# A two-layer attention and mixture tower on eight cores: the order of the engines' step tables

**Profile.** One profiled execution on the slowest core, in us unless ns is written; L12 is line 12 of the kernel. 1 busy time (PEld: TensorE's weight loads), 2 busy tenths in 40 slices (PEclk: granted clock), 3 DMA queues, 4 the chain that ended last, 5 costly groups with the idle time before them and its releaser, 6 DMA issues.

```text
span 264.3 us, 5438 instructions; the slowest of 8 cores (262.7 to 264.3 us)
## 1 busy us (share of the span) xinstructions
PE 252.5 (96%) x1868; PEld 125.6 (48%) x1868; DVE 213.7 (81%) x555; ACT 152.5 (58%) x217; POOL 134.8 (51%) x258
## 2 busy tenths in 40 slices
...
GB/s 116 257 101 100 131 14 2 62 63 60 33 33 1 2 107 14 59 63 2 0 62 60 30 96 2 3 0 2 2 0 3 2 0 2 20 2 18 3 22 20
DMA packets 12040, 10.37 MB, mean 39 GB/s; under 512 B 4398, under 2 KB 11246, under 8 KB 11886
## 3 DMA queue, kind: packets, MB, share of 16 engines
...
HBM read 3.12 MB, written 0.52 MB: 14 GB/s over the span
## 4 chain that ended last, share of the span: by engine, by line
PE 74%; DVE 16%; issue 4%; ACT 2%; POOL 2%; DMA 1%; DVEq 0%; ACTq 0%
PE c_bank L1660 20%; PE g_bank L1467 20%; PE m_bank L1467 11%; PE s_bank L1644 11%; PE s_bank L1492 3%; PE s_bank L1467 2%; DVE shift L1251 2%; PE c_bank L1492 2%; DMA bn_col<-bn_pack 1%; DVE part_sum L1279 1%; DVE hid_lo L1293 1%; DVE ln_stats L1181 1%; DVE y_tmp L1326 1%; ACT probs L947 1%; DVE o_tmp L1411 1%
## 5 line engine op out<-in xcount | busy, mean ns | idle before, releaser
L947 ACT ACTIVATE probs<-s_bank,exp_scale 128x1024 f32<-128x1024 f32 x64 | 71.1, 1111 | 32.6 <-PE s_bank L1644 30.6
L1251 DVE TENSOR_REDUCE shift<-m_bank 128x2 f16<-128x1020 f32 x60 | 73.2, 1221 | 20.2 <-PE m_bank L1467 19.7
L1660 PE MATMUL c_bank<-probs,xn 128*64 128x512 f32 (+1 forms) x256 | 64.7, 609 | 0.0
L814 POOL TENSOR_TENSOR z_all<-z_whole,z_all 128x512 f16<-128x512 f32 x16 | 18.4, 1161 | 37.3 <-ACT z_whole L912 37.3
L796 POOL TENSOR_TENSOR ln_r<-ln_var,minus_half 128x4 f32<-128x4 f32 x16 | 16.9, 1058 | 36.0 <-DVE ln_var L1186 36.0
L1660 PEld LDWEIGHTS c_bank<-probs,xn 128*64 128x64 f32 (+1 forms) x256 | 14.6, 135 | 28.1 <-issue 26.6
L1644 PE MATMUL s_bank<-q_both,k_twice 64*128 64x512 f16 x128 | 24.8, 383 | 0.5 <-ACT probs L947 0.4
L1644 PE MATMUL s_bank<-q_shift,k_one 64*128 64x512 f16 x128 | 24.3, 376 | 0.0
L1467 PE MATMUL m_bank<-k_twice,q_both 64*128 64x510 f16 x112 | 21.6, 382 | 0.5 <-DVE shift L1251 0.4
L820 POOL TENSOR_TENSOR y_tmp<-y_tmp 128x256 f32<-128x256 f32 x14 | 10.5, 750 | 19.0 <-DVE y_tmp L1326 19.0
L874 ACT ACTIVATE xt<-g_bank 128x512 f16<-128x512 f16 (+1 forms) x14 | 10.0, 716 | 14.8 <-PE g_bank L1563 7.5
...
## 6 DMA issues: line engine op xcount, KB each, us to landing
...
```

Of the source, the lines that this page charges most:

```text
L814: g.tensor_tensor(z_all[:, k, 1, :], z_whole[k % 2][:], z_all[:, k, 0, :], ALU.subtract).then_inc(heads_lo_in.sem, 1)
L947: a.activation(probs[m % PROBS][:], s_pair[:], ACT.Exp, scale=exp_scale[:, of:of + 1]).then_inc(probs_ready.sem, 1)
L1251: v.tensor_reduce(to, max_banks(b, m)[:, :, 0:T], axis=AX, op=ALU.max, negate=True).then_inc(max_ready.sem, 1)
L1660: last = t_.matmul(c_bank[s * D:(s + 1) * D, :], xn1[b % 2][0:keys, j, :], probs[q % PROBS][0:keys, s, :], start=j == 0, stop=j == NB - 1, ...
```

**Old kernel.**

| | before |
|---|---|
| median of 3 runs | 266.01 us (265.85 to 266.06) |
| profiled execution, slowest core's span | 264.3 us |
| spans of the 8 cores | 262.7 to 264.3 us |
| granted TensorE clock, mean of a core | 0.993 to 0.998 of full speed |
| TensorE matmul busy | 252.5 us (96%) |
| VectorE busy | 213.7 us (81%) |
| ScalarE busy | 152.5 us (58%) |
| GpSimd busy | 134.8 us (51%) |
| chain that ended last, by engine | PE 74%, DVE 16%, issue 4% |

**Reference program.**

```python
h = tok(x)                                  # sign(x) convolved (3 taps, 128 -> 64) with sign(kernel), batch norm
h = h + attn0(layernorm(h))                 # 8 heads, softmax over all keys, contexts of x itself, VO per head
h = h + ffn0(layernorm(h))                  # gelu hidden 256, softmax gate, best one of 8 experts
h = h + attn1(layernorm(h))                 # relu(q k^T) causal, divided by the row number, one head
h = h + ffn1(layernorm(h))                  # router, 2 best of 6 experts of three layers, softmax of the two

# attn0
q = einsum('btd,hrd->bhtr', x, Q); k = einsum('bud,hrd->bhur', x, K)
attn = softmax(einsum('bhtr,bhur->bhtu', q, k) / sqrt(64))
out = einsum('bhtd,hde->bte', einsum('bhtu,bud->bhtd', attn, x), VO)
```

**Change tried.** The tables of all five engines (TensorE, VectorE, ScalarE, GpSimd, SyncE) are given in another order. The order was found by local search in a model fed with durations of the trace. No step is added or taken away and no function is changed; steps written `what@b` are now written `what@b.0`, which reads the same. Since TensorE's table hands out the PSUM banks, some steps also get another bank. The core of the diff:

```diff
@@ the step tables @@
 PE_STEPS = """
-warm@0.27 xq@0 warm@0.2 spread_bn@0 conv@0 warm@0.4 turn_heads@0 warm@0.36 turn_head_peaks@0 warm@0.20 spread_heads@0
-xq@1 warm@0.12 conv@1 warm@0.12 xt1@0 warm@0.22 z@0.0 z@0.1 warm@0.10 z@0.2 max@0.0 max@0.1 warm@1.12 turn_wo@0
-warm@1.6 max@0.2 z@0.3 warm@1.5 max@0.3 warm@1.14 max@0.4 warm@1.24 shift@0.0 warm@1.4 max@0.5 xq@2 fold_model@0
-warm@1.9 max@0.6 scores@0.0 max@0.7 scores@0.1 ctx@0.0 scores@0.2 ctx@0.1 shift@0.1 max@0.8 scores@0.3 ctx@0.2 xt1@1
...
-max@3.15 ctx@3.8 ctx@3.9 scores@3.11 shift@3.3 lg@1.0 xt2@2 ctx@3.10 ctx@3.11 scores@3.12 lg@1.1 lg@1.2 lg@1.3 hid@2
-scores@3.13 ctx@3.12 e1@0.0 av@1 gate@2 scores@3.14 y@2.0 y@2.1 scores@3.15 ctx@3.13 ctx@3.14 ctx@3.15 y@2.2 e1@0.1
-vo@3.0 sums@3.0 vo@3.1 y@2.3 vo@3.2 vo@3.3 xt4@1 e1@0.2 e2@0.0 rh@1 e2@0.2 e1@1.0 e1@1.1 o@0.0 rl@1 o@0.1 xt2@3 o@0.2
-hid@3 e2@1.0 o@0.3 warm@2.20 gate@3 y@3.0 xt3@2 y@3.1 zl@2 y@3.2 y@3.3 e1@1.2 lg@2.0 lg@2.1 lg@2.2 lg@2.3 e2@1.2 vl@2
-o@1.0 av@2 xt3@3 warm@2.7 zl@3 vl@3 o@1.1 o@1.2 lg@3.0 lg@3.1 lg@3.2 warm@2.4 xt4@2 o@1.3 rh@2 e1@2.0 e1@2.1 lg@3.3
-rl@2 e1@2.2 av@3 e2@2.0 e2@2.2 warm@2.12 o@2.0 o@2.1 o@2.2 xt4@3 o@2.3 rh@3 e1@3.0 e1@3.1 e1@3.2 rl@3 e2@3.0 e2@3.2
-ol@3.0 ol@3.1 ol@3.2 osum@3.1
+warm@0.27 xq@0.0 warm@0.2 conv@0.0 spread_bn@0.0 warm@0.4 turn_heads@0.0 warm@0.36 turn_head_peaks@0.0 warm@0.20
+xq@1.0 spread_heads@0.0 warm@0.12 warm@0.12 xt1@0.0 conv@1.0 warm@0.22 z@0.0 z@0.1 warm@0.10 z@0.2 max@0.0 z@0.3
+max@0.1 warm@1.12 warm@1.6 max@0.2 warm@1.5 max@0.3 warm@1.14 max@0.4 warm@1.24 shift@0.0 warm@1.4 max@0.5 warm@1.9
+scores@0.0 max@0.6 xq@2.0 turn_wo@0.0 scores@0.1 max@0.7 fold_model@0.0 ctx@0.0 shift@0.1 scores@0.2 max@0.8 ctx@0.1
...
+shift@3.3 xt2@2.0 lg@1.0 ctx@3.10 ctx@3.11 scores@3.12 lg@1.1 lg@1.2 lg@1.3 hid@2.0 e1@0.0 scores@3.13 ctx@3.12 av@1.0
+gate@2.0 y@2.0 scores@3.14 y@2.1 scores@3.15 ctx@3.13 ctx@3.14 ctx@3.15 y@2.2 vo@3.0 sums@3.0 vo@3.1 y@2.3 vo@3.2
+vo@3.3 e1@0.1 e1@0.2 xt4@1.0 e2@0.0 rh@1.0 e1@1.0 e2@0.2 warm@2.20 warm@2.7 o@0.0 e1@1.1 xt3@2.0 rl@1.0 xt2@3.0
+hid@3.0 o@0.1 o@0.2 zl@2.0 vl@2.0 o@0.3 warm@2.4 gate@3.0 y@3.0 lg@2.0 y@3.1 lg@2.1 lg@2.2 lg@2.3 y@3.2 y@3.3 e2@1.0
+av@2.0 e1@1.2 e2@1.2 o@1.0 xt3@3.0 o@1.1 zl@3.0 xt4@2.0 vl@3.0 o@1.2 rh@2.0 lg@3.0 lg@3.1 lg@3.2 e1@2.0 lg@3.3 rl@2.0
+o@1.3 e1@2.1 av@3.0 e1@2.2 e2@2.0 e2@2.2 warm@2.12 o@2.0 o@2.1 xt4@3.0 o@2.2 rh@3.0 e1@3.0 e1@3.1 o@2.3 e2@3.0 rl@3.0
+e1@3.2 ol@3.0 e2@3.2 ol@3.1 ol@3.2 osum@3.1
 """
 DVE_STEPS = """
-clear@0 signs@0 bn_pair@0 kernel_signs@0 heads_first@0 conv@0 moments1@0 heads_peak@0 heads_tops@0 centre1@0 parts1@0
-heads_split@0.0 conv@1 heads_split@0.1 moments1@1 max@0.0 max@0.1 max@0.2 max@0.3 max@0.4 wo_turned@0 centre1@1
-max@0.5 shift_row@0 max@0.6 weight_peaks@0 max@0.7 parts1@1 max@0.8 max@0.9 max@0.10 weight_tops@0 max@0.11
-weight_scales@0 max@0.12 max@0.13 max@0.14 max@0.15 max@1.0 max@1.1 max@1.2 max@1.3 max@1.4 max@1.5 max@1.6 max@1.7
...
-gate_end@2 centre4@1 y@2.0 y@2.1 route_end@0 parts4@1 y@2.2 sums@3.0 vo@3.0 vo@3.1 y@2.3 vo@3.2 vo@3.3 moments3@2
-moments2@3 centre3@2 centre2@3 o@0.0 parts2@3 rl@1 o@0.1 route@1 o@0.2 hid@3 parts3@2 gate@3 o@0.3 gate_end@3 y@3.0
-y@3.1 zl@2 y@3.2 y@3.3 lg@2.0 lg@2.1 moments3@3 lg@2.2 lg@2.3 route_end@1 centre3@3 parts3@3 o@1.0 av@2 moments4@2
...
+clear@0.0 signs@0.0 kernel_signs@0.0 bn_pair@0.0 heads_first@0.0 conv@0.0 moments1@0.0 centre1@0.0 heads_peak@0.0
+heads_tops@0.0 parts1@0.0 heads_split@0.0 conv@1.0 heads_split@0.1 moments1@1.0 centre1@1.0 max@0.0 max@0.1 max@0.2
+max@0.3 max@0.4 shift_row@0.0 max@0.5 max@0.6 wo_turned@0.0 max@0.7 parts1@1.0 max@0.8 weight_peaks@0.0 max@0.9
+weight_tops@0.0 max@0.10 max@0.11 weight_scales@0.0 max@0.12 max@0.13 max@0.14 max@0.15 max@1.0 max@1.1 max@1.2
...
+route_end@0.0 gate@2.0 moments4@1.0 gate_end@2.0 centre4@1.0 y@2.0 parts4@1.0 y@2.1 y@2.2 sums@3.0 vo@3.0 vo@3.1 y@2.3
+vo@3.2 vo@3.3 moments3@2.0 centre3@2.0 moments2@3.0 centre2@3.0 parts3@2.0 parts2@3.0 o@0.0 rl@1.0 route@1.0 hid@3.0
+o@0.1 o@0.2 gate@3.0 zl@2.0 gate_end@3.0 y@3.0 o@0.3 lg@2.0 y@3.1 y@3.2 lg@2.1 lg@2.2 lg@2.3 y@3.3 moments3@3.0 av@2.0
...
 """
 ACT_STEPS = """
-xq@0 bn_rows@0 xq@1 xt1@0 z@0.0 z@0.1 z@0.2 z_whole@0.0 z_whole@0.1 stack@0.0 z@0.3 z_whole@0.2 z_whole@0.3 shift@0.0
-exp@0.0 xq@2 exp@0.1 exp@0.2 shift@0.1 exp@0.3 xt1@1 exp@0.4 exp@0.5 context@0.0 exp@0.6 z@1.0 shift@0.2 z_whole@1.0
...
+xq@0.0 bn_rows@0.0 xq@1.0 xt1@0.0 z@0.0 z@0.1 z_whole@0.0 z_whole@0.1 z@0.2 z_whole@0.2 stack@0.0 z@0.3 z_whole@0.3
+shift@0.0 exp@0.0 xq@2.0 exp@0.1 shift@0.1 exp@0.2 exp@0.3 xt1@1.0 exp@0.4 context@0.0 exp@0.5 z@1.0 z@1.1 z_whole@1.0
...
 """
 POOL_STEPS = """
-signs@1 root1@0 z_low@0.0 z_low@0.1 signs@2 root1@1 z_low@0.2 z_low@0.3 consts@0 z_low@1.0 z_low@1.1 split_rows@0
...
+root1@0.0 signs@1.0 z_low@0.0 z_low@0.1 z_low@0.2 signs@2.0 z_low@0.3 root1@1.0 consts@0.0 z_low@1.0 z_low@1.1
...
 """
 SP_STEPS = """
-stack@0.0 stack@0.1 stack@0.2 stack@0.3 shift@0.1 sums@0.0 shift@0.2 stack@1.0 shift@0.3 sums@0.1 stack@1.1 sums@0.2
...
+stack@0.0 stack@0.1 stack@0.2 stack@0.3 shift@0.1 shift@0.2 stack@1.0 shift@0.3 sums@0.0 sums@0.1 stack@1.1 shift@1.0
...
 """
```

More of the change, by code:

```diff
@@ L95 @@
 PE_STEPS = """
-warm@0.27 xq@0 warm@0.2 spread_bn@0 conv@0 warm@0.4 turn_heads@0 warm@0.36 turn_head_peaks@0 warm@0.20 spread_heads@0
-xq@1 warm@0.12 conv@1 warm@0.12 xt1@0 warm@0.22 z@0.0 z@0.1 warm@0.10 z@0.2 max@0.0 max@0.1 warm@1.12 turn_wo@0
-warm@1.6 max@0.2 z@0.3 warm@1.5 max@0.3 warm@1.14 max@0.4 warm@1.24 shift@0.0 warm@1.4 max@0.5 xq@2 fold_model@0
-warm@1.9 max@0.6 scores@0.0 max@0.7 scores@0.1 ctx@0.0 scores@0.2 ctx@0.1 shift@0.1 max@0.8 scores@0.3 ctx@0.2 xt1@1
-max@0.9 scores@0.4 ctx@0.3 max@0.10 turn_weight_peaks@0 scores@0.5 z@1.0 max@0.11 spread_weights@0 scores@0.6 ctx@0.4
@@ L101 @@
[L101 to L115, removed]
@@ L116 @@
-vo@2.1 max@3.10 scores@3.4 rh@0 vo@2.2 scores@3.5 max@3.11 ctx@3.2 ctx@3.3 shift@3.2 scores@3.6 max@3.12 ctx@3.4
-ctx@3.5 max@3.13 scores@3.7 xt3@1 vo@2.3 max@3.14 scores@3.8 zl@1 vl@1 rl@0 scores@3.9 ctx@3.6 ctx@3.7 scores@3.10
-max@3.15 ctx@3.8 ctx@3.9 scores@3.11 shift@3.3 lg@1.0 xt2@2 ctx@3.10 ctx@3.11 scores@3.12 lg@1.1 lg@1.2 lg@1.3 hid@2
-scores@3.13 ctx@3.12 e1@0.0 av@1 gate@2 scores@3.14 y@2.0 y@2.1 scores@3.15 ctx@3.13 ctx@3.14 ctx@3.15 y@2.2 e1@0.1
-vo@3.0 sums@3.0 vo@3.1 y@2.3 vo@3.2 vo@3.3 xt4@1 e1@0.2 e2@0.0 rh@1 e2@0.2 e1@1.0 e1@1.1 o@0.0 rl@1 o@0.1 xt2@3 o@0.2
@@ new lines @@
+max@0.1 warm@1.12 warm@1.6 max@0.2 warm@1.5 max@0.3 warm@1.14 max@0.4 warm@1.24 shift@0.0 warm@1.4 max@0.5 warm@1.9
+scores@0.0 max@0.6 xq@2.0 turn_wo@0.0 scores@0.1 max@0.7 fold_model@0.0 ctx@0.0 shift@0.1 scores@0.2 max@0.8 ctx@0.1
+scores@0.3 xt1@1.0 ctx@0.2 scores@0.4 max@0.9 ctx@0.3 turn_weight_peaks@0.0 scores@0.5 max@0.10 z@1.0 z@1.1
+spread_weights@0.0 max@0.11 scores@0.6 ctx@0.4 shift@0.2 ctx@0.5 scores@0.7 max@0.12 z@1.2 z@1.3 scores@0.8 max@0.13
+ctx@0.6 scores@0.9 max@0.14 ctx@0.7 max@0.15 scores@0.10 ctx@0.8 max@1.0 shift@0.3 scores@0.11 max@1.1 ctx@0.9
@@ new lines @@
+scores@0.12 max@1.2 ctx@0.10 scores@0.13 max@1.3 ctx@0.11 scores@0.14 max@1.4 shift@1.0 ctx@0.12 scores@0.15 max@1.5
+ctx@0.13 ctx@0.14 max@1.6 scores@1.0 ctx@0.15 max@1.7 scores@1.1 ctx@1.0 max@1.8 scores@1.2 shift@1.1 vo@0.0 sums@0.0
+max@1.9 scores@1.3 vo@0.1 vo@0.2 max@1.10 scores@1.4 vo@0.3 max@1.11 scores@1.5 ctx@1.1 ctx@1.2 ctx@1.3 max@1.12
+scores@1.6 shift@1.2 conv@2.0 ctx@1.4 scores@1.7 ctx@1.5 ctx@1.6 scores@1.8 ctx@1.7 xt2@0.0 scores@1.9 max@1.13
+hid@0.0 ctx@1.8 ctx@1.9 xt1@2.0 max@1.14 scores@1.10 xq@3.0 z@2.0 gate@0.0 z@2.1 y@0.0 z@2.2 max@1.15 y@0.1 y@0.2
@@ new lines @@
+z@2.3 shift@1.3 scores@1.11 max@2.0 y@0.3 max@2.1 scores@1.12 ctx@1.10 max@2.2 ctx@1.11 scores@1.13 max@2.3 ctx@1.12
+scores@1.14 max@2.4 shift@2.0 ctx@1.13 scores@1.15 ctx@1.14 max@2.5 ctx@1.15 scores@2.0 max@2.6 vo@1.0 vo@1.1 max@2.7
+scores@2.1 sums@1.0 ctx@2.0 max@2.8 scores@2.2 vo@1.2 vo@1.3 shift@2.1 max@2.9 scores@2.3 ctx@2.1 ctx@2.2 max@2.10
+scores@2.4 ctx@2.3 xt3@0.0 max@2.11 scores@2.5 conv@3.0 zl@0.0 shift@2.2 max@2.12 scores@2.6 ctx@2.4 ctx@2.5
+scores@2.7 vl@0.0 ctx@2.6 scores@2.8 lg@0.0 lg@0.1 xt1@3.0 ctx@2.7 scores@2.9 max@2.13 z@3.0 lg@0.2 z@3.1 scores@2.10
@@ new lines @@
+max@2.14 ctx@2.8 ctx@2.9 xt2@1.0 lg@0.3 scores@2.11 max@2.15 hid@1.0 z@3.2 ctx@2.10 z@3.3 max@3.0 av@0.0 shift@2.3
+gate@1.0 max@3.1 y@1.0 y@1.1 max@3.2 scores@2.12 y@1.2 max@3.3 scores@2.13 ctx@2.11 max@3.4 scores@2.14 shift@3.0
+y@1.3 scores@2.15 max@3.5 ctx@2.12 ctx@2.13 max@3.6 scores@3.0 ctx@2.14 ctx@2.15 scores@3.1 max@3.7 ctx@3.0 scores@3.2
+max@3.8 xt4@0.0 shift@3.1 vo@2.0 sums@2.0 vo@2.1 max@3.9 scores@3.3 vo@2.2 rh@0.0 scores@3.4 max@3.10 ctx@3.1 ctx@3.2
+ctx@3.3 max@3.11 scores@3.5 vo@2.3 shift@3.2 max@3.12 scores@3.6 ctx@3.4 xt3@1.0 scores@3.7 max@3.13 rl@0.0 zl@1.0
@@ new lines @@
+vl@1.0 max@3.14 scores@3.8 ctx@3.5 ctx@3.6 scores@3.9 ctx@3.7 max@3.15 scores@3.10 ctx@3.8 ctx@3.9 scores@3.11
```

(19 more changed lines are left out.)

52 lines of the change are left out of this document (28 added, 24 removed).

**Forecast.** TensorE was taken to bound the middle and chains the two ends. The terms 1.0 (front) + 0.8 (tail) - 0.2 (middle) gave 1.6 us less, 264.4 us, with a range of 262.6 to 266.3 us.

**After the run.** Slower: a run takes 1.3% more time than it did.

| | before | after |
|---|---|---|
| median | 266.03 us (4 runs, 265.85 to 266.46) | 269.43 us (4 runs, 269.33 to 270.55) |
| ratio to before | | 1.013 (95% interval 1.0112 to 1.0147) |
| profiled execution, slowest core's span | 264.3 us | 267.6 us |
| spans of the 8 cores | 262.7 to 264.3 us | 266.9 to 267.6 us |
| TensorE / VectorE / ScalarE busy | 252.5 / 213.7 / 152.5 us | 252.2 / 213.5 / 153.1 us |

The change makes the kernel 3.4 us slower. The recorded busy times are the same within 0.6 us, and TensorE's time without work is 3.6 us longer. That this is about as much as the kernel lost is in part chance: some of that idle time lies where nothing is lost, as is shown behind the experiments. TensorE's granted clock was no lower than before (mean of a core 0.996 to 1.000 of full speed).

What follows compares the result with a forecast made beforehand.

Steps and rivals of the forecast that it cites:

- Step 1: In front of the first attention scores: they start about 1.2 us earlier, filled idle time carries through, 1.0 us gained.
- Step 2: Busy middle: reordering gains next to nothing; maxima ahead of scores may delay an exponential now and then, 0.2 us lost.
- Step 3: Tail: work of the next layer moves up between waits into part of TensorE's idle time, 0.8 us gained.
- The scenario of the other side: Tail: 27 warming matmuls together delay VectorE's work over 1 us, tail about 2 us longer, some 266.8 us; slower 0.15.

Runs made afterwards that it cites:

- four parts: Four runs on the kernel before, new order only to about 83, 83 to 108, 108 to 182 us, or behind: 267.48, 267.47, 268.63, 267.52 us.

**Why the prediction was wrong.**

**What was forecast.** 1.6 us faster, 264.4 us, from 1.0 us gained in front of the first scores, 0.8 us in the tail and 0.2 us lost in the middle. Measured: 3.4 us slower, 266.03 to 269.43 us, ratio 1.013 (1.0112 to 1.0147). All three terms missed, the tail's in its sign too.

**The main cause.** The new order of the middle, from about 80 to 182 us, costs 2.1 us of the 3.4 us: with the old order put back there, and only front and tail new, the kernel took 267.49 us, 1.25 us over the one before. The tail costs about 1.0 us (with only the tail new, 267.52 us, 1.1 us over), the front nothing. TensorE bounds the middle and works through its list strictly in order, so what counts is how much other work stands in that list between a handover to another engine and the step that needs the answer. The new order has too little of it in places, and TensorE stands still: from 80 to 182 us it waits for 0.8 us in front of a gate, for 0.3 us for ScalarE's hidden layer and for 0.2 us in front of a maximum, where the kernel before has one wait of 0.2 us. Between marks at which both orders have done the same steps on TensorE (the start of the scores of a block; medians of the 8 cores):

| part | length before | after | TensorE idle before | after |
|---|---|---|---|---|
| start to sequence 1, block 9 | 81.5 us | 81.4 us | 4.3 us | 5.7 us |
| from there to sequence 3, block 11 | 97.9 us | 100.2 us | 0.2 us | 1.6 us |
| from there to the end | 84.5 us | 85.6 us | 7.3 us | 7.9 us |

The middle part on the slowest core, before and after (from:to length, then PE busy):

```profile
81.77:179.66 97.89, 97.72 (x656) 39.17 (x655) 82.81 (x174) 67.21 (x90) 44.92 (x78) 1.00 0.14 34
```

```profile
81.70:181.90 100.20, 98.60 (x655) 39.02 (x654) 84.54 (x185) 67.68 (x91) 46.16 (x79) 1.00 0.14 33
```

So waits that the profile shows make up 1.4 of the 2.3 us of the middle and 0.6 of the 1.1 us of the tail. In the rest, 0.9 and 0.5 us, TensorE counts as busy: the same matmuls take longer in the new order, and why is not shown. In front TensorE is idle for 1.4 us more and no time is lost, so the 3.6 us of more idle time in the whole kernel are no measure of the loss.

**A handover, shown by one step.** With the old order put back at 80 to 107 us the kernel took 269.30 us; with VectorE's split of a normalised block moved, in addition, from behind one maximum to ahead of it, it took 268.61 us. The split had stood between two maxima, and TensorE waited 0.79 us in front of the next; with the step moved that wait was gone, and 0.58 us of the gain was still there at the end. In the kernel after itself the split does not delay TensorE, since GpSimd is idle beside it; so this shows how a handover costs, and is no share of the 2.1 us. Where versions with a part of the new order had one or two fillers less ahead of a maximum, a wait of 1.1 or 1.3 us appeared, about as long as VectorE's reduction of a maximum, 1.22 us.

**Step 1, the gain in front (forecast 1.0 us, measured none).** Its start was right: the first scores came at 26.39 instead of 27.82 us, 1.4 us earlier on that core (1.2 us by the medians of all versions with the new front and all with the old one), where 1.2 us had been forecast, because VectorE's copy of the shift row no longer stands behind a maximum. The filling was right too: from 20 to 40 us TensorE's idle time fell from 1.28 to 0.43 us. The step that failed is that filled idle time carries through the busy middle, 1.0 us of it. The matmuls taken from ahead of the first scores had still to be done, and behind them the new order opened other waits. In the kernel after, from 43 to 53 us:

```profile
43.73 0.60 PE L1471 MATMUL g_bank<-xt,a_w 128*128 128x512 f16 x2 [0.44 <-DVE rescale L1165]
...
48.45 0.39 PE L1471 MATMUL m_bank<-k_twice,q_both 64*128 64x510 f16 x2 [0.31 <-DVE shift L1255]
...
51.96 0.39 PE L1471 MATMUL m_bank<-k_twice,q_both 64*128 64x510 f16 x2 [0.62 <-DVE shift L1255]
```

These are 1.37 us; the kernel before has 0.45 us there:

```profile
44.52 0.39 PE L1467 MATMUL m_bank<-k_twice,q_both 64*128 64x510 f16 x2 [0.26 <-DVE shift L1251]
...
51.67 0.39 PE L1467 MATMUL m_bank<-k_twice,q_both 64*128 64x510 f16 x2 [0.19 <-DVE shift L1251]
```

At block 10 of the first sequence the new order was 0.25 us behind. With the front alone new, the lag at 82 us was 0.05 us. An engine that starts earlier wins nothing if the work it put off meets later handovers.

**Step 2, the middle (forecast 0.2 us lost, measured 2.1 us), the step that decided.** The reasoning was that TensorE is busy all the time there, so the same matmuls in another order can't gain. They did gain nothing, but that says nothing of what they can lose: a full TensorE is the result of well placed fillers, and some that moved opened waits that nothing gave back. The term was too small by a factor of ten. The loss was put on exponentials that come late; the waits shown are TensorE's own, for VectorE's and ScalarE's results. The view that was missing was not the busy share but the margin of each handover. In the kernel before, the low part of the hidden layer was ready at 88.56 us and the gate started at 88.82 us, a margin of 0.26 us:

```profile
87.81 0.75 DVE L1293 SCALAR_TENSOR_TENSOR hid_lo<-hid,hid_down,hid_hi 128x512 f16<-128x512 f32 x1
...
88.82 0.18 PE L1704 MATMUL g_bank<-bias_rows,ones_rows 128*128 128x32 bf16 x1
```

In the new order two steps, a projection and a maximum, no longer stand ahead of the gate, and TensorE waited 0.75 us for it. With the projection put back ahead, the wait fell to 0.34 us, another of 0.27 us came 5 us later, and 0.17 us was won.

**Step 3, the tail (forecast 0.8 us gained, measured 1.0 us lost).** TensorE's idle time there, such as 4.0 of the last 24.3 us, was taken for room. The new order did not fill it: from the same mark to the end it grew from 7.3 to 7.9 us, because one chain through ScalarE and VectorE got longer. A dummy Gelu has one purpose, to load ScalarE's table while it waits; the new order placed it behind the Gelu it was to prepare. The load of 1.28 us then began only after the matmul, and moving that one step back took the kernel from 269.43 to 268.94 us and halved the tail's own lag, 1.02 to 0.50 us. With it TensorE's idle time in the tail is back to 7.4 us; the other half of the loss passes while TensorE counts as busy. To a model that knows steps by their durations alone such a step looks like any other; whether the search fell for that is not on record. The Trainium skill, "ScalarE: Activation LUTs", section "What ACT_TABLE_LOAD costs", has a measured load of about 1283 ns, which the trace agrees with (1.28 us in all nine loads); it adds about 1380 ns of drain for a switch, and no row here shows that: the first Gelu starts 0.02 us after the end of the load.

**The scenario of the other side.** It named the right side with another mechanism: 27 warming matmuls in a row, ahead of the first output products, and a tail 2 us longer, 266.8 us. They take 1.5 us there (210.45 to 211.99 us), but the operand of the transposes behind the next products was ready only at 213.15 us and they ran at 213.27 us, so much of this time would have been a wait anyhow. That is read from the trace; no run moved the warming matmuls. The tail's loss was half of the 2 us, and half of that was the table load.

**A rival, more changes between matmul shapes.** A pair of maxima is followed after 0.22 us by scores of the same shape and after 0.31 us by anything else, and contexts in a row save 0.15 us each (1.87 us for two, 1.01 us for one). The Trainium skill, "TensorEngine Tiling (Array Packing)", section "Key Properties", says that a change of the tiling mode drains TensorE, and the trace agrees in kind. But the tables have 52 neighbours of the first sort in both orders, and 20 against 17 of the second: at most 0.45 us of 3.4 by these two sorts. The contexts of the middle do take 0.3 us longer on the slowest core. That leaves some 0.6 of the 0.9 us without a cause. Short waits may be in it: matmuls of 512 columns start 0.22 us apart and are recorded as 0.38 us long, so up to 0.16 us of a wait does not show as idle. How much they make up was not measured.

**A rival, a lower clock.** The granted clock was 0.996 to 1.000 of full speed on the cores after, and 0.993 to 0.998 before, so it is not the cause.

**What stays open.** The parts don't add up: alone in the new order four parts cost 5.5 us together, against 3.4 us in the whole. With the old order put back at 80 to 107 us the lag was gone at the end of that stretch (0.12 us), and 50 us later it was 1.76 us, where the kernel after has 1.84 us. Of the 2.1 us of the middle only the gate's wait was tested in the kernel after, and filling half of it gave 0.17 us. What the other waits cost each is open, and so is the cause of the 0.9 us in the middle and the 0.5 us in the tail in which TensorE counts as busy.
